# A decoder kernel: the choice of the experts' tokens, the place of one scaling in the delta loop, and the transposes of the second cross attention

### What is the reference?

```python
# delta rule: the loop over tokens
def step(S, x):
    q_t, k_t, v_t, b_t, g_t = x
    S = S * jnp.exp(g_t)[..., None, None]
    for i in range(NH):                      # NH = 2
        ki, vi, bi = (k_t[:, i], v_t[:, i], b_t[:, i])
        kv = jnp.einsum('bhk,bhkv->bhv', ki, S)
        S = S + bi[..., None, None] * jnp.einsum('bhk,bhv->bhkv', ki, vi - kv)
    o_t = jnp.einsum('bhk,bhkv->bhv', q_t, S)
    return (S, o_t)
o = o * jax.lax.rsqrt(jnp.mean(o * o, axis=-1, keepdims=True) + EPS) * o_norm_weight

# the experts choose tokens: e = 8, n = 2048, k = 512
S = jax.nn.sigmoid(xt @ Wg).T
G, I = jax.lax.top_k(S, k)
ex = xt[I]
hid = jax.nn.gelu(jnp.einsum('ekh,ehf->ekf', ex, W1) + b1[:, None, :], approximate=False)
out = (jnp.einsum('ekf,efh->ekh', hid, W2) + b2[:, None, :]) * G[..., None]
new_x = jnp.zeros_like(xt).at[I.reshape(-1)].add(out.reshape(-1, h))

# second cross attention: 16 heads of 16, 154 keys
scores = jnp.einsum('bhqd,bhkd->bhqk', q, k) / jnp.sqrt(jnp.float32(DK))
scores = jnp.where(attn_mask[:, None, :, :], jnp.float32(-1000000000.0), scores)
attn = jax.nn.softmax(scores, axis=-1)
ctx = jnp.einsum('bhqk,bhkd->bhqd', attn, v)
```

### What was edited?

Stage A: the scaling of a chunk's new values ("vt") becomes the first of the steps in its slot of the order, where it was the last, behind convolutions, output norms and weighing. Stage C: the cut by ties and ranks works on both marks at once (one matmul with a constant "later", one scan that starts anew for each expert, one smaller chain); the positions that the one-hots compare are bf16 around zero; comparisons of a digit are cut 12:4 instead of 8:8; weight blocks 2 and 3 are split behind the choice; gathers are awaited in pairs; the second bias times the weight is made by GpSimd beforehand ("offset"), and VectorE adds the weighted result in one operation per 128 tokens, each followed by its scatter; stage D's engines start on the last scatter instead of on the first block read back. Stage E: a turn takes two score tiles in halves of 64 rows each, the upper rows into one bank that ScalarE evicts, the lower into another that VectorE evicts; the second pair's turn comes ahead of exponentials 1 to 3.

```diff
--- before.py
+++ after.py
@@ -461,7 +461,7 @@
                 chain = 0 <= C < NC
                 late, early = 0 <= A_ < NC, B_ < NC
                 if early:
-                    fill[5] += [("vt", B_)]
+                    fill[5].insert(0, ("vt", B_))
                 order += [("ks", C)] * chain + [("Y", A_, 3)] * late + [("kq", B_)] * early + fill[0]
                 order += [("X", A_, 3)] * late + [("u", C)] * chain + [("xi", B_)] * early + fill[1]
                 order += [("Y", A_, 4)] * late + [("su", C)] * chain + [("Y", B_, 1)] * early + fill[2]
...
@@ -1538,19 +1538,24 @@
-            on_pool = lambda u: u % 2 or u < 4
+            on_pool = lambda u: u != 3 and u % 2 or u == 0
...
-            S, ge, eq, w3, rk_, rest = (t_(n, ET) for n in ("S", "ge", "eq", "w3", "rk", "rest"))
+            S, least, rest = (t_(n, ET) for n in ("S", "least", "rest"))
+
+            marks, cum = (t_(n, [P, 2] + ET[1:]) for n in ("marks", "cum"))
+            resets, later = t_("resets", [P, 2, NE0, NT]), t_("later", [P, P])
+            rk_ = cum[:, 0]
+            CUT, MID = 3 * NT // 4, CAP // 2
             SN = t_("SN", [P, NT, NE0])
             ST = t_("ST", [P, 4 * P])
             onesb = t_("onesb", [P, P], BF16)
-            th, cand, cnt, room, best = (t_(n, [P, NE0]) for n in ("th", "cand", "cnt", "room", "best"))
+            th, room, best = (t_(n, [P, NE0]) for n in ("th", "room", "best"))
             cands = t_("cands", [P, NT3 + 1, NE0])
             ges = t_("ges", [P, NT, NT3, NE0], BF16)
             digits = const("digits").rearrange("p (b v) -> p b v", v=NT3 + 1)
-            iota = t_("iota", [P, CAP])
+            iota = t_("iota", [P, CAP], BF16)
             info = t_("info", [P, NE0, NT, 5], BF16)
...
@@ -1561,20 +1566,20 @@
-            work += [("turn", 0, 0), ("turn", 0, 2)]
+            work += [("split", 2), ("split", 3), ("turn", 0, 0), ("turn", 0, 2)]
             parts = [(e_, f) for e_ in range(NE0) for f in range(FT)]
             for i in range(len(parts) + LAG):
...
@@ -1583,6 +1588,8 @@
                         work += [("pick", e_ + 1)]
+                    if f == 3:
+                        work += [("offset", e_)]
                     if 2 <= f < 6 and e_ + 2 < NE0:
                         work += [("code", e_ + 2, f - 2)]
                     if i % FH == 0 and 2 * FH <= i < (NU - 2) * FH:
...
@@ -1593,7 +1600,7 @@
                     work += [("scatter", i // FT - 1)]
-            order = [("norm", "C", NT // 2 - 1), ("ln", "C", NT // 2 - 1), ("split", 0), ("split", 1), ("split", 2), ("split", 3), ("logits",), ("flip",)]
+            order = [("norm", "C", NT // 2 - 1), ("ln", "C", NT // 2 - 1), ("split", 0), ("split", 1), ("logits",), ("flip",)]
             order += [("digit", i) for i in range(ND)] + [("ties",), ("ranks",)] + work
             at = {}
...
@@ -1635,9 +1645,9 @@
-            for c in (tied, chosen, turned, listed):
+            for c in (tied, tied, turned, listed):
                 c.mark()
-            x_done["C"] = [(x_back[0], 16)]
+            x_done["C"] = [(scattered, 16 * SB * NE0)]
...
@@ -1732,18 +1742,14 @@
                         for n in range(NT):
-                            t.wait_ge(counted.sem, counted.at[s[1], 2 * n // NT])
+                            t.wait_ge(counted.sem, counted.at[s[1], int(n >= CUT)])
                             i = t.e.matmul(b.ap[:, 0:NT3 * NE0], onesb[:, :], ges[:, n].rearrange("p v e -> p (v e)"),
                                            start=n == 0, stop=n == NT - 1, skip_group_check=True)
                     elif what == "ties":
                         t.wait_ge(tied.sem, tied.n)
-                        t.e.matmul(b.ap[:, 0:NE0], ones, cnt[:, :], start=True, stop=True, skip_group_check=True)
-                        t.e.matmul(b.ap[:, P:2 * P], const("tri"), fe(eq), start=True, stop=True, skip_group_check=True)
-                        i = t.e.matmul(b.ap[:, 2 * P:3 * P], ones, fe(eq), start=True, stop=True, skip_group_check=True)
+                        i = t.e.matmul(b.ap[:, 0:2 * P], ones, both(marks), start=True, stop=True, skip_group_check=True)
                     elif what == "ranks":
-                        t.wait_ge(chosen.sem, chosen.n)
-                        t.e.matmul(b.ap[:, P:2 * P], const("tri"), fe(ge), start=True, stop=True, skip_group_check=True)
-                        i = t.e.matmul(b.ap[:, 2 * P:3 * P], ones, fe(ge), start=True, stop=True, skip_group_check=True)
+                        i = t.e.matmul(b.ap[:, 0:2 * P], later[:, :], both(marks), start=True, stop=True, skip_group_check=True)
                     elif what == "pick":
                         e_ = s[1]
...
@@ -1754,7 +1760,7 @@
-                        t.wait_ge(gathered[e_ % 2], 16 * SB * (e_ // 2 + 1))
+                        t.wait_ge(gathered[e_ % 2][m // 2], 16 * 2 * (e_ // 2 + 1))
                         for j in range(2):
...
@@ -1772,15 +1778,6 @@
                                       k == 0, k == KD - 1)
                     i.then_inc(b.filled, 1)
 
-            def rank(v, b):
-
-                part = lambda lo: b.ap[:, lo:lo + P].rearrange("p (e n) -> p e n", e=NE0)
-                v.step(v.e.tensor_copy(w3[:], part(2 * P))); v.settle()
-                v.step(v.e.tensor_tensor_scan(fe(rk_), ones[:, 0:P], fe(w3), 0.0, ALU.mult, ALU.add)); v.settle()
-                v.step(v.e.tensor_tensor(rk_[:], rk_[:], w3[:], ALU.subtract)); v.settle()
-                v.step(v.e.tensor_copy(cand[:, :], rk_[:, :, 0])); v.settle()
-                v.e.tensor_tensor(rk_[:], rk_[:], part(P), ALU.add).then_inc(b.emptied, 1)
-
             def vector(v):
                 fence(v, "C")
...
@@ -1806,10 +1806,11 @@
-                            tiles = slice(half * NT // 2, (half + 1) * NT // 2)
+                            tiles = slice(CUT, NT) if half else slice(0, CUT)
+                            nt_ = tiles.stop - tiles.start
                             v.e.tensor_tensor(ges[:, tiles], SN[:, tiles].unsqueeze(2)
-                                              .broadcast_to([P, NT // 2, NT3, NE0]),
-                                              cands[:, 1:].unsqueeze(1).broadcast_to([P, NT // 2, NT3, NE0]),
+                                              .broadcast_to([P, nt_, NT3, NE0]),
+                                              cands[:, 1:].unsqueeze(1).broadcast_to([P, nt_, NT3, NE0]),
                                               ALU.is_ge).then_inc(counted.sem, 1)
...
@@ -1819,26 +1820,25 @@
                         v.step(v.e.tensor_reduce(th[:, :], cands[:].rearrange("p v e -> p e v"), AX, ALU.max)); v.settle()
                     elif what == "ties":
                         v.wait_ge(turned.sem, 2)
-                        v.step(v.e.tensor_tensor(eq[:], S[:], bc(th[:, :], NT), ALU.is_equal))
-                        v.step(v.e.tensor_tensor(ge[:], S[:], bc(th[:, :], NT), ALU.is_gt)); v.settle()
-                        v.e.reduce_sum(cnt[:, :], ge[:], AX).then_inc(tied.sem, 1)
+                        for k, op in enumerate((ALU.is_gt, ALU.is_equal)):
+                            v.e.tensor_tensor(marks[:, k], S[:], bc(th[:, :], NT), op).then_inc(tied.sem, 1)
                         filled(v, *s)
-                        v.step(v.e.tensor_scalar(room[:, :], b.ap[:, 0:NE0], -1.0, float(CAP), ALU.mult, ALU.add))
-                        rank(v, b)
+                        v.e.tensor_tensor_scan(both(cum), both(resets), b.ap[:, 0:2 * P], 0.0, ALU.mult, ALU.add).then_inc(b.emptied, 1)
                         emptied(v, *s)
-                        v.settle()
-                        v.step(v.e.tensor_tensor(rk_[:], rk_[:], bc(cand[:, :], NT), ALU.subtract)); v.settle()
-                        v.step(v.e.tensor_tensor(rk_[:], rk_[:], bc(room[:, :], NT), ALU.is_le)); v.settle()
-                        v.step(v.e.tensor_tensor(rk_[:], rk_[:], eq[:], ALU.mult)); v.settle()
-                        v.e.tensor_tensor(ge[:], ge[:], rk_[:], ALU.add).then_inc(chosen.sem, 1)
-                        v.wait_ge(chosen.sem, chosen.n)
+                        v.step(v.e.tensor_scalar(room[:, :], cum[:, 0, :, NT - 1], -1.0, float(CAP), ALU.mult, ALU.add)); v.settle()
                     elif what == "ranks":
+
                         filled(v, *s)
-                        rank(v, b)
+                        v.e.tensor_tensor(both(cum), both(cum), b.ap[:, 0:2 * P], ALU.add).then_inc(b.emptied, 1)
                         emptied(v, *s)
-                        v.step(v.e.tensor_tensor(rk_[:], rk_[:], bc(cand[:, :], NT), ALU.subtract)); v.settle()
-                        v.step(v.e.tensor_tensor(rk_[:], rk_[:], ge[:], ALU.mult)); v.settle()
-                        v.step(v.e.tensor_scalar(rk_[:], rk_[:], -1.0, None, ALU.add)); v.settle()
+                        v.wait_ge(tied.sem, tied.n)
+                        v.step(v.e.tensor_tensor(least[:], cum[:, 1], bc(room[:, :], NT), ALU.min)); v.settle()
```

(145 more changed lines are left out.)

### What did one profiled run look like?

How to read it: one execution, slowest core, us unless ns; L and a number is a source line. 1 busy time by engine, 2 the same in 40 slices (tenths; PEclk the granted TensorE clock), 3 DMA queues, 4 the chain that set the end, 5 groups by cost and what they waited for, 6 DMA issues and landing times. The chain is left out here.

```text
span 2439.4 us, 64582 instructions
## 1 busy us (share of the span) xinstructions
PE 2216.3 (91%) x27107; PEld 1839.1 (75%) x27107; DVE 1566.8 (64%) x3459; ACT 1183.8 (49%) x3280; POOL 721.7 (30%) x886
## 2 busy tenths in 40 slices
PE   5899999999989999838996899999986999999998
PEld 4688888887766888727885566667765888888887
DVE  5776666666544665466773576756667676777766
ACT  4655554554315777504553576756762333333332
POOL 2444324432324444224664434310110101101110
PEclk9899999998999999858998899999998999999999
DMA  4010101010103000022434100000000000000001
GB/s 141 28 37 11 37 28 37 11 37 33 37 3 116 19 19 15 14 79 72 120 95 80 52 2 2 2 1 2 2 9 14 20 27 27 20 27 27 20 8 35
DMA packets 87969, 83.49 MB, mean 34 GB/s; under 512 B 27264, under 2 KB 83456, under 8 KB 86272
## 3 DMA queue, kind: packets, MB, share of 16 engines
q1 hardware_dynamic: 81536, 70.98, 9.2%
q0 software_dynamic: 6144, 8.39, 2.1%
HBM read 68.71 MB, written 10.65 MB: 33 GB/s over the span
## 5 line engine op out<-in xcount | busy, mean ns | idle before, releaser
L2712 PE MATMUL bank<-f_XH,f_wp 128*128 128x512 f32 x1088 | 364.6, 396 | 5.9 <-DVE f_XL L2822 5.9
L2712 PEld LDWEIGHTS bank<-f_XH,f_wp 128*128 128x128 f32 x1088 | 208.4, 192 | 48.5 <-issue 5.0
L2712 PEld LDWEIGHTS bank<-f_wp,f_Hp 128*128 128x128 f32 x1632 | 214.3, 191 | 27.5 <-DVE X L2849 16.0
L2712 PE MATMUL bank<-f_wp,f_Hp 128*128 128x256 f32 x1632 | 218.5, 283 | 16.2 <-DVE X L2849 15.4
L2896 POOL TENSOR_TENSOR f_wp<-wa,f_wp 128x768 fp32r<-128x768 f32 x34 | 62.9, 1850 | 521.5 <-ACT f_wp L2862 521.5
L2712 PE MATMUL bank<-f_XL,f_wp 128*128 128x512 f32 x544 | 215.9, 397 | 0.0
L2847 DVE SCALAR_TENSOR_TENSOR X<-bank,f_w,X 128x256 f32<-128x256 f32 x512 | 211.4, 476 | 0.0
L805 DVE SCALAR_TENSOR_TENSOR a_acc<-a_praw,a_convw,a_acc 128x256 f32<-128x256 f32 x345 | 200.3, 587 | 9.4 <-ACT a_acc L950 1.2
L2885 ACT ACTIVATE f_Hp<-f_H 128x512 fp32r<-128x512 f32 x136 | 85.9, 632 | 223.9 <-DVE f_H L2834 223.9
L888 DVE COPY_PREDICATED wa<-masks,bank 128x512 f32<-128x512 uint8 x128 | 93.4, 732 | 109.9 <-PE bank L706 109.9
L2883 ACT ACTIVATE f_G<-bank 128x512 f32<-128x512 f32 x136 | 81.4, 598 | 165.4 <-PE bank L2712 165.4
(11 more groups left out here) (396 smaller groups left out, 5506.4 us busy)
## 6 DMA issues: line engine op xcount, KB each, us to landing
wa<-in_c_w SPq DMA_DIRECT2D x64, 256.0 KB, 3.1
wa<-in_f_gu SPq DMA_DIRECT2D x34, 256.0 KB, 2.8
wb<-grown SPq DMA_DIRECT2D x4, 1536.0 KB, 7.7
a_KQg<-grown SPq DMA_DIRECT2D x4, 1536.0 KB, 7.6
wa<-in_f_d SPq DMA_DIRECT2D x34, 128.0 KB, 2.8
a_E<-decays SPq DMA_DIRECT2D x16, 256.0 KB, 4.0
X<-in_x SPq DMA_DIRECT2D x4, 512.0 KB, 5.3
wa<-in_a_wqkv SPq DMA_DIRECT2D x1, 2048.0 KB, 8.5
```

What stands on the lines that cost most here:

```text
L2712: i = t.e.matmul(out_, lhsT[x], rhs[y], start=n == 0 and k == 0, stop=n == 2 and k == nk - 1, skip_group_check=True)
```

### How fast was the old version?

| what | us |
| --- | --- |
| median of 3 runs | 2430.54 (2429.56 to 2443.2) |
| the profiled execution's own time | 2441.57 |
| its span in the trace | 2439.4 |
| TensorE matmuls busy | 2216.3 (91%) |
| VectorE / ScalarE / GpSimd busy | 1566.8 / 1183.8 / 721.7 |
| 1055 to 1100 us (choice of tokens): TensorE / VectorE busy | 14.31 / 33.15, granted clock 0.50 |
| 1130 to 1400 us (token experts and their end): TensorE busy | 237.79 of 270 |
| 1605 to 1852 us (second cross attention): TensorE / VectorE / ScalarE busy | 230.52 / 143.66 / 156.41 |
| page, a fused multiply and add of VectorE from a bank, 128x256 (L2847) | 476 ns each |

### What was expected?

The path was taken to run through three stages the edits touch: choice of tokens -10.6, experts' end -2, second cross attention -10, delta loop -5; sum -28, from 2430.5 to about 2403 us, 8 in 10 between 2388 and 2421.

### Faster or slower?

Run time went down by 1.5%.

The changed kernel took 2397.55 us (median of 4 runs, 2390.79 to 2406.49) against 2434.43 us of the kernel before (4 runs): a ratio of 0.9847, 95% interval 0.9813 to 0.9881, about -37 us. The forecast was -28, with a range that holds the time; but its terms were not those of the trace. The profiled executions span 2400.5 us and 2439.4.

| mark | before | after | difference | of this stretch |
| --- | --- | --- | --- | --- |
| last residual addition of the delta loop starts | 731.3 | 712.8 | -18.5 | -18.5 |
| last residual addition of the first cross attention | 1035.4 | 1012.9 | -22.5 | -4.0 |
| first matmul of the token experts | 1109.0 | 1080.8 | -28.2 | -5.7 |
| last group of the experts' second matmul | 1316.3 | 1281.5 | -34.8 | -6.6 |
| first scores of the windowed attention | 1352.7 | 1313.9 | -38.8 | -4.0 |

A forecast was written before the change was run, and what follows sets the result against it.

The forecast's parts named there:

- the delta loop: Scaling moved ahead of the norms ends TensorE's 9.2 us bank wait, but the norms' chain comes 0.4 us later: -5 us.
- the experts' loop: Token experts' loop: full of matmuls, so it keeps its time.
- the second cross attention: TensorE sets the pace; half-row transposes save 0.27 us twice in each of 32 groups, 17 at most, counted as -10.
- the first gather: Choice of tokens: a first turn that waits for two gathers only, -0.9 us.
- the rank chain: Choice of tokens, tie marks to one-hots: one scan and one matmul round less, 9.5 us to about 5.7, -3.8.
- the token experts: Loop keeps its time; at its end the first scatter follows one fused operation instead of four, -2 us; choice of tokens, -10.6.
- The choice itself: Choice of tokens: one serial chain with TensorE nearly idle, so its length is time; together about -10.6 us.
- The weight blocks out of ScalarE's way: Choice of tokens: two of four weight-block copies ahead of the exponential move behind the choice, -1.9 us.
- The ten digits: Choice of tokens: first comparisons -1.5 us with half GpSimd's weight work gone; 3:1 cut about 0.1 per digit, -1.
- The one-hots in bf16: Choice of tokens: one-hots, 6.42 us, read bf16 positions instead of f32; an estimate of -1.5 us.
- The end of the experts: TensorE waits 20.9 us for the next norm; first scatter follows one fused operation instead of four, -2 us.
- The strongest way to the other side: Eviction between exponentials delays scores 0.6 us 32 times, cross attention about +9; GpSimd offsets eat the rest; near 2435 us.

### Why the forecast time came out, and why its terms did not

**The sum.** About 28 us less were forecast, about 37 measured (2434.43 to 2397.55). The range held by luck: the delta loop and the experts' loop gave more than was forecast, the second cross attention and the first gather less, and these misses offset each other. No term but that of the rank chain came close to what was measured.

**The main cause: the moved scaling in the delta loop, forecast -5, measured -16.** Moved alone, in an otherwise unchanged kernel, it gave a ratio of 0.9933 (0.991 to 0.9956), -16 us (-22 to -11) of the -37; in its trace the loop ended 17.9 us earlier. The forecast saw the wait right: TensorE waited 9.2 us for the bank that VectorE's scaling frees, in six pieces (and once more, 1.26 us, near the start of the loop). It cut this down, for fear that the norms, now 0.4 us later, would take some of it back. They took less than it feared: with the scaling moved alone all waits of TensorE in the loop fell by 7.9 us. What it left out was the clock, no smaller a part: in the same two traces the time at a clock of 0.50 fell from 47.8 to 27.3 us, by an estimate worth half of that, some 10 us.

In the trace of before, behind each of the five waits of 1.65 to 1.83 us, the granted clock fell from 1.00 to 0.50 for some 3.5 us, and groups of four matmuls took 0.53 us instead of 0.32. With extra matmuls put into the wait, so that TensorE did not stand still, these five falls were gone; the filler was 7.6 us too long for the five waits in all, and behind each of them the work was on time again, so the five falls had cost about 7.8 us. This price is a term of its own for every recurring wait of TensorE. It is not paid each time: in another trace with the same loop two of the five waits had no fall behind them, and the loop ended 5.2 us earlier than in the trace of before. The page of the Trainium skill "TensorE: Matmul & The Clock Gate", section "HAM oscillation — how this bites in real kernels", tells of a loop in which each round's wait makes the clock fall again, so that its cost is paid in every round. The trace of the kernel before agrees for the five long waits, and has no fall behind the sixth, of 0.53 us; the trace with two falls missing agrees for three of the five.

**The second cause: the token experts, forecast -12.6 with the choice, measured -16.3, but in other places.** In the traces this is as much as the first cause, but no run holds this part alone. From the last residual addition of the first cross attention to the first scores of the windowed attention it took 316.4 to 318.6 us in the four traces with the old code and 300.6 to 301.6 in the four with the new one. The choice itself gave -5.7 us instead of -10.6:

- The rank chain: forecast -3.8, measured -4.2 (9.48 to 5.29 us). This step was right.
- The weight blocks out of ScalarE's way: forecast -1.9, measured -0.9 (13.0 to 12.05 us from the last residual addition to the first use of the scores). ScalarE then waited 1.80 us for TensorE's logits, so the other engine's chain set the end.
- The ten digits: forecast -2.5, measured -1.1. The first became 2.5 us shorter (5.38 to 2.92 us), more than the 1.5 forecast for it, but the 12:4 cut made the others longer, 2.82 us from one to the next instead of 2.69: that it "lets TensorE finish sooner", 1 us in all, had the wrong sign. TensorE starts 1.00 us behind the start of the comparisons instead of 0.77, since it waits for twelve tiles and not for eight, and is busy for 0.90 us instead of 1.00, so VectorE's wait behind the comparisons grew from 0.72 to 0.85 us.
- The one-hots in bf16: forecast -1.5, measured -2.1 up to the gather's first issue.
- The first gather: forecast -0.9, measured +2.7 (11.5 to 14.25 us from the first issue to the first expert matmul; the three other traces with the code of before have 12.4 to 12.5). GpSimd's first two issues took 3.48 and 2.73 us instead of 1.52 and 1.21. With the f32 positions put back alone they took 1.52 and 1.21, with all gathers awaited 1.39 and 1.02; but in two traces with the code of before the third took 2.47 instead of 1.28, so the reason stays open.

The experts' loop was to keep its time, since TensorE was said to be full there. It got 6.6 us shorter (207.3 to 200.7 us): TensorE was busy for 19.5 to 19.7 of 20 us in six of ten slices before, and for all 20 in nine of ten after. Waits for gathers, 4.2 us in seven pieces, were in the trace of before and were not read. With all gathers awaited again the loop took 204.8 us, with f32 positions again 204.2. But it also began sooner then: the whole way from the first one-hot to the first scores of the windowed attention took 254.2 and 254.5 us against 253.7 in the changed kernel and 263.7 in the kernel before. So neither of these two edits is what carries the 10 us, and no run shows which one does. The end of the experts gave -4.0 instead of -2. The first scatter is issued 1.3 us behind the start of VectorE's last additions instead of 3.3 (1282.46 against 1281.15; 1319.32 against 1316.00), and the operations that start the next stage no longer come between the data's return and its statistics.

**The second cross attention: forecast -10, measured -2 (-8 to +3) with this part alone.** The price of the transposes was right (0.77 us for sixteen half ones against 1.04 for eight full ones), and so was what the forecast took off it: in every second group the output matmul still starts 2.4 us behind the scores, because it waits for ScalarE's copy, and that turn's saving is lost. A pair of groups became 0.6 us shorter, which is 10 us over 16 pairs, and 23 groups in the middle of the stage took 135.6 us instead of 142.2, in each of seven traces with the new or the old order. What is missing is at the two ends. Near the end of the stage TensorE waits 0.7 to 0.8 us in one piece for a bank that ScalarE's eviction frees, where it had waited 0.4 us for VectorE. This the forecast had not counted. In the changed kernel's profile the clock fell to 0.50 behind such a wait, and two groups took 15.2 us instead of 11.5; in two of the four traces with the new turns it did not. At the start of the stage the clock fell behind a wait of 1.35 us in this profile and not in that of before, worth 2.8 us; the wait is the same in both, and with the old turns one trace had this fall too. In the one trace of the new turns without either fall the stage took 196.8 us against 204.0, so -7 us is what the edit gives when the clock stays up.

The strongest way to the other side named the right place, the eviction between the exponentials, with the wrong mechanism: the eviction does not delay the scores, it frees the bank. Put behind one more exponential, it made the waits 1.3 us long and the stretch from the first to the last scores 196.5 us instead of 186.1. Its other half did not come either: GpSimd's 32 products for the second bias took 0.94 us each and not 0.6, but VectorE's fused operations took the 477 ns expected of them, and the last scatter was not held.

**What belongs to no edit.** The end of the first cross attention, whose instructions are the same, came 4.0 us nearer in the profile. There TensorE waits 1.2 us for GpSimd in all the traces; the clock fell to 0.50 behind it in seven of the eight, three of them with the changed kernel's code there, and did not in the changed kernel's own profile. The stretch took 300.1 us in that one and 303.7 to 304.4 in the others. So these 4 us are chance, and the 38.9 us between the two profiles should not be read as the sum of the edits. The falls behind short waits vary from run to run, and single runs of the kernel before spread over 24 us (2425.7 to 2449.7), so a difference of a few us between two traces is no proof of an edit.

### What carries over to other kernels?

A wait of TensorE that recurs can cost more than its length: add the slow stretch behind it, and look for the order on the other engine that removes it, since moving one 0.4 us operation ahead of the norms gave more here than any rewritten chain. In a loop where TensorE looks full, read its waits all the same: in most slices of 20 us 0.3 to 0.5 were missing. And judge an edit over the loop and the way to it together, since what was put back inside the loop here (4 us) was mostly won again ahead of it and behind it. Where a loop shares few banks, ask which eviction frees the bank that TensorE takes next, and put that one early, before asking what the data depends on.

### What did the runs show of the hardware?

- A stand of 1.65 to 1.83 us of TensorE in a loop that was otherwise full was followed by a fall of the granted clock to 0.50, for some 3.5 us, five times out of five in one trace and three out of five in another of the same instructions; with TensorE kept busy in its place there was no fall at any of the five. Waits of 0.7, 1.2 and 1.35 us were followed by a fall in some traces and by none in others.
- An f32 matmul of the identity by 128 columns ran as two instructions, 28 for 14, at 0.12 us each (3.39 us), while a transpose of the same size is one: eight transposes are eight rows in the profile.
- VectorE compared 128x512 with a scalar in 0.27 us from bf16 (16 in 4.29) and 0.40 us from f32 (16 in 6.42), both with a bf16 result.
- GpSimd's issue of the same indirect gather took between 1.01 and 3.48 us; the third of the first four took 1.28 us in one trace and 2.47 in two others with the same code.
